# Key projections of a second attention made one stage earlier, stage ends cut into token halves, weight products moved

## The diff under test

Keys of groups 0 and 1 of A2 are projected at the end of T1 and taken there by ScalarE; GpSimd puts them together in A2. A2 then projects six tiles instead of eight, and the query of group 0 comes first. The product that mixes A3's weights starts in F1 (its first step), goes on in T1, and ends in A2's head, in two banks that live from F1 to A2. In F1 the weight products come after the first hidden products. In T1 the statistics, the correction and the sum go by halves. At the ends of the expert stages (M0, M2) and of L1, the last products are made for one half of the tokens and then for the other.

```diff
+            self.key_whole = [sb(f"key_whole{g}", [P, T]) for g in range(self.AHEAD)]
+            self.key_high = [m.sb(f"{kind}_key_high{g}", [P, T], F32R) for g in range(self.AHEAD)]
+            self.keys_projected, self.keys_whole, self.keys_high = \
+                (G.sem(f"cross_keys_{n}") for n in ("projected", "whole", "high"))
...
+    def project_keys(self, pe, ps):
+        pe.wait_ge(self.loaded, self.all_loaded)
+        for g in range(self.AHEAD):
+            pe.matmul(ps[g][:], self.Wk[:, g, :], self.kT[:], start=True, stop=True).then_inc(self.keys_projected, 1)
+    def take_keys(self, act, ps):
+        act.wait_ge(self.made, 3)
+        for g in range(self.AHEAD):
+            act.wait_ge(self.keys_projected, g + 1)
+            act.activation(self.key_whole[g][:], ps[g][:], ACT.Relu, bias=self.kbias[:, g:g + 1])\
+               .then_inc(self.keys_whole, 1)
+            act.wait_ge(self.keys_whole, g + 1)
+            act.activation(self.key_high[g][:], self.key_whole[g][:], ACT.Copy).then_inc(self.keys_high, 1)
...
+    def fold_rest(self, pe, ps):
         pe.matmul(ps[1][:, 0:P], self.wvT[:], self.mix_v[:], start=True, stop=True)
         pe.matmul(ps[1][:, P:2 * P], self.bv_wide[:], self.mix_v[:], start=True, stop=True)
...
+        psR = [m.ps(f"psR{i}", [P, T]) for i in range(BANKS - len(psF))] + list(psF)
+        psC = [m.ps(f"psC{i}", [P, T]) for i in range(BANKS)]
...
+        tiles = [(g, s) for g in range(NG) for s in range(2) if s or not crossed or g >= wts.AHEAD]
+        NB = len(tiles)
+        operands_for = [tiles.index((g, 1)) + 1 for g in range(NG)]
...
+                if lora:
+                    lora.scale_mixed(act, psF)
...
+                def split(n, part, rest, out, side, signal):
+                    pool.tensor_scalar(part.bitcast(F32), part.bitcast(F32), wts.low_mask[:, side:side + 1], None, ALU.mult)\
+                        .then_inc(masked, 1)
+                    pool.wait_ge(masked, n + 1)
+                    pool.tensor_tensor(out, part.bitcast(F32), rest, ALU.add).then_inc(signal, 1)
...
+                def early_operand(g):
+                    pool.wait_ge(wts.keys_high, g + 1)
+                    split(g, wts.key_high[g][:], wts.key_whole[g][:], Kop[g][:], sides[0][3], early_ready)
+                    pool.wait_ge(early_ready, g + 1)
...
+                    early_operand(0)
+                    copy_keys(0)
+                    fill()
+                    early_operand(1)
+                    copy_keys(1)
+                    for n in range(1, NB):
+                        make_operand(n)
+                        g, s = tiles[n]
+                        if s == 0:
+                            pool.wait_ge(op_ready, n + 1)
+                            copy_keys(g)
+                    pool.tensor_tensor(G.X[:], xs[:], xs[:], ALU.add).then_inc(x_kept, 1)
...
+                if lora:
+                    lora.fold_rest(pe, psF)
...
+                    elif lora and n:
+                        pe.wait_ge(lora.made, lora.all_made)
...
-                    if halved and n == NB:
+                    if halved and not crossed and n == NB:
                         turn_max(0)
                     if n == (NB if halved else 2):
                         values()
-                    if n > 2:
-
-                        for _ in range(min(3 if causal else 2, (FIRST if halved else NT * GH) - done)):
+                    if n > (1 if crossed else 2):
+                        for _ in range(min(2 if wts.mixed else 3, (FIRST if halved else NT * GH) - done)):
                             rows(done)
+                            if crossed and done == BATCH + 2:
+                                turn_max(0)
                             done += 1
...
                     take_operand(0)
-                    take_operand(1)
...
+        out_of = lambda x, t: psa[(NCH - 2) % 2][:, t * P:(t + 1) * P] if x == NX - 1 and t > 1 else psY[x % 2][:, t, :]
...
+                def last_outputs():
+                    x, first = NX - 1, first_chunk[NX - 1]
+                    activated.wait(pe, first + 1)
+                    if gated:
+                        weights.second_ready(pe, x)
+                    added.wait(pe, x - 1)
+                    for i in range(2):
+                        for n in range(first, NCH):
+                            activated.wait(pe, n + 1)
+                            for t in leave.tiles(i):
+                                mm = pe.matmul(out_of(x, t), act_[n % RING][:, t * P:(t + 1) * P],
+                                               weights.second(x)[:, n - first, :], start=(n == first and t % 2 == 0),
+                                               stop=(n == NCH - 1 and t % 2 == 1), skip_group_check=True)
+                        mm.then_inc(last_out, 1)
...
+                for r in range(4):
+                    project_outputs(r, 0)
+                    turn_outputs(r + 4)
+                for r in range(4):
+                    project_outputs(r, 1)
+                for half in range(2):
+                    for r in range(4, PAIRS):
+                        project_outputs(r, half)
...
+        psS, psM = psF[0][:, 0:2], psF[1][:, 0:3 * P].rearrange("p (n d) -> p n d", n=3)
...
-                ternary.add_sizes(pe, psS)
-                fourier.tensor(pe, psM, 0)
...
-                fourier.tensor(pe, psM, 1)
+                ternary.add_sizes(pe, psS)
+                fourier.tensor(pe, psM, 0)
...
+                        fourier.tensor(pe, psM, 1)
...
+                lora.fold_rank(pe, psF)
                 leave.tensor(pe, busy=True)
...
-                leave.scalar(act, lambda act: lora.scale_mixed(act, psF))
+                leave.scalar(act, lambda act: cross.take_keys(act, psH))
...
-                lora.fold_rank(pe, psF)
...
+                cross.project_keys(pe, psH)
                 lora.fold_weights(pe, psF)
                 leave.tensor(pe, busy=True)
...
+                def correct(i):
+                    half = leave.half(i)
+                    rooted.wait(dve, i + 1)
+                    dve.scalar_tensor_tensor(out=sh[:, half], in0=mv[:, half, 0], scalar=-1.0, in1=rs[:, half],
+                                             op0=ALU.mult, op1=ALU.mult).then_inc(shifted.sem, 1)
+                    kept.wait(dve)
+                    shifted.wait(dve, i + 1)
+                    for t in leave.tiles(i):
+                        dve.scalar_tensor_tensor(out=G.X[:, t, :], in0=wts.rows[:, 0, :], scalar=sh[:, t:t + 1],
+                                                 in1=G.X[:, t, :], op0=ALU.mult, op1=ALU.add)\
+                            .then_inc(corrected.sem, 1)
...
+                    if t == 2:
+                        correct(1)
                     if t % 2 == 0:
                         projected.wait(dve, t + 2)
+                        corrected.wait(dve, t + 2)
...
+                spread_of(0)
+                lora.mix(dve, psF)
+                correct(0)
+                spread_of(1)
                 leave.vector(dve, add)
```

More of the change, by code:

```diff
@@ L571, in attention_stage @@
         TAKEN = 4 if crossed else 2
-        high = [m.sb(f"high{i}", [P, T], F32R) for i in range(TAKEN)]
+        high = [m.sb(f"high{i}", [P, T], F32R) for i in range(TAKEN - crossed)]
         if crossed:
-            whole = [m.sb(f"whole{i}", [P, T]) for i in range(TAKEN)]
+            whole = [m.sb(f"whole{i}", [P, T]) for i in range(TAKEN - 1)] + wts.key_whole[:1]
+            high += wts.key_high[:1]
         VA = m.sb("VA", [P, NT, H, BLOCK])
@@ L766, in _, with fill @@
-                if crossed:
-                    pool.tensor_tensor(x, xs[:], xs[:], ALU.add).then_inc(x_kept, 1)
-                else:
+                def fill():
+                    for tile in negmax:
+                        last = pool.memset(tile[:].bitcast(F32), 0.0)
+                    if crossed:
+                        last.then_inc(filled, 1)
+                    pool.memset(VA[:, :, :, HD:HD + 1], 1.0)
+                    pool.memset(VA[:, :, :, HD + 1:BLOCK], 0.0).then_inc(filled, 1)
@@ new lines, in make_operand, with copy_keys @@
+                def make_operand(n):
+                    g, s = tiles[n]
+                    pool.wait_ge(high_ready, n + 1)
+                    pool.wait_ge(op_ready, n)
+                    split(n + wts.AHEAD - 1, high[n % TAKEN][:], whole[n % TAKEN][:], sides[s][2][g][:], sides[s][3], op_ready)
+                def copy_keys(g):
+                    for hh in range(GH):
+                        pool.tensor_copy(Kone[g][block(hh), hh, :], Kop[g][block(hh), :]).then_inc(keys_by_pool, 1)
+                        pool.wait_ge(keys_by_pool, GH * (g - (not crossed)) + hh + 1)
@@ new lines, in _ @@
+                if crossed:
+                    early_operand(0)
[5 more added lines that the diff above has]
+                        make_operand(n)
+                        g, s = tiles[n]
+                        if s == 0:
```

(75 more changed lines are left out.)

66 lines of the change are left out of this document (29 added, 37 removed).

## The computation

```python
# third layer norm's input: linear attention, then a feed-forward part with gelu (stages L1, F1)
x = x + _linear_attention(_layernorm(x, ln1_g, ln1_b), Wq, Wk, Wv, Wo)
x = x + gelu(_layernorm(x, ln2_g, ln2_b) @ Wf1) @ Wf2
# ternary weights (stage T1)
h = gelu(x @ absmean(W_fc))
x = _layernorm(x + layernorm(h, ln_w, ln_b) @ absmean(W_proj))
# second attention (stage A2): keys and values are inputs and don't depend on x
q = relu(x @ Wq_w.T + Wq_b)
k = relu(keys @ Wk_w.T + Wk_b)
v = relu(values @ Wv_w.T + Wv_b)
x = _layernorm(x + softmax(q k^T / sqrt(8)) v)       # 16 heads of 8
# third attention (stage A3): low-rank products are added to the weights of q and v
q = q + (q @ a_q) @ b_q * 2
v = v + (v @ a_v) @ b_v * 2
```

## Baseline

| what | value |
|---|---|
| median of 3 runs | 524.08 us (522.41 to 541.6) |
| profiled execution | 522.35 us |
| its span on the slowest core | 520.8 us |
| TensorE busy | 469.8 us, 90% |
| VectorE busy | 295.7 us, 57% |
| ScalarE busy | 236.0 us, 45% |
| GpSimd busy | 136.2 us, 26% |
| stretch of F1, T1 and the head of A2 | 277.8 to 329.0 us |

### Its profile

How to read it: one execution, slowest core, us unless ns; L and a number is a source line. 1 busy time by engine, 2 the same in 40 slices (tenths; PEclk the granted TensorE clock), 3 DMA queues, 4 the chain that set the end, 5 groups by cost and what they waited for, 6 DMA issues and landing times. The chain is left out here.

```text
span 520.8 us, 9875 instructions; the slowest of 8 cores (516.4 to 520.8 us)
## 1 busy us (share of the span) xinstructions
PE 469.8 (90%) x2818; PEld 337.2 (65%) x2818; DVE 295.7 (57%) x723; ACT 236.0 (45%) x459; POOL 136.2 (26%) x155
## 2 busy tenths in 40 slices
PE   3989996999999969999997788899998989899984
PEld 1456654888888847999885573555546965555542
DVE  3466633455345564877527564878814454988614
ACT  1645553232232417555431246466662325666740
POOL 6370001633257031000001416885001014300002
PEclk9999999899999989999998888899998998999996
DMA  4400000513344020000003505000000000000000
GB/s 117 110 3 1 1 2 1 182 47 92 92 127 128 1 56 6 2 2 1 2 1 97 92 0 165 1 1 1 2 1 0 3 1 0 2 2 1 1 2 20
DMA packets 21993, 17.78 MB, mean 34 GB/s; under 512 B 5523, under 2 KB 18340, under 8 KB 21942
## 3 DMA queue, kind: packets, MB, share of 16 engines
q1 hardware_dynamic: 21078, 16.36, 11.9%
q10 hardware_dynamic: 864, 0.79, 0.6%
HBM read 16.88 MB, written 0.26 MB: 33 GB/s over the span
## 5 line engine op out<-in xcount | busy, mean ns | idle before, releaser
L1108 DVE TENSOR_REDUCE A_negmax<-A_psR 128x1 fp32r<-128x512 f32 (+3 forms) x192 | 110.4, 618 | 25.4 <-PE A_psR L894 16.0
L734 ACT ACTIVATE A_PT<-A_psC 128x512 f32<-128x512 f32 (+3 forms) x177 | 88.7, 548 | 53.7 <-PE A_psC L930 31.9
L269 POOL TENSOR_TENSOR g_rstd<-g_spread,g_minus_half 128x2 f32<-128x2 f32 (+1 forms) x18 | 13.3, 741 | 293.7 <-DVE g_spread L221 274.4
L891 PE MATMUL A_psR<-g_Kone,A_Qop 128*128 128x512 f32 (+3 forms) x192 | 79.2, 430 | 4.3 <-DVE A_negmax L1108 1.4
L891 PEld LDWEIGHTS A_psR<-g_Kone,A_Qop 128*128 128x128 f32 x192 | 37.3, 196 | 39.9 <-issue 37.4
L1390 ACT ACTIVATE M_gate<-M_psg,gated_weights_M_b 128x512 f32<-128x512 f32 x36 | 24.8, 688 | 58.0 <-PE M_psg L166 57.5
L930 PE MATMUL A_psC<-A_Qmax,g_Kone 128*128 128x512 f32 x120 | 49.5, 424 | 1.6 <-ACT A_whole L672 1.5
L1613 DVE SCALAR_TENSOR_TENSOR M_act<-M_psa,gated_weights_M_b,M_gate 128x512 f32<-128x512 f32 x36 | 27.0, 750 | 41.0 <-PE M_psY L1459 36.9
L949 PE MATMUL g_psX<-A_PT,A_VA 128*32 128x512 f32 (+3 forms) x384 | 46.0, 551 | 2.9 <-ACT A_PT L734 2.7
L1459 PEld LDWEIGHTS M_psY<-gated_weights_M_W,M_act 128*128 128x128 f32 x288 | 37.2, 191 | 2.9
L1459 PE MATMUL M_psY<-gated_weights_M_W,M_act 128*128 128x128 f32 x288 | 37.4, 274 | 0.0
(11 more groups left out here) (423 smaller groups left out, 993.0 us busy)
## 6 DMA issues: line engine op xcount, KB each, us to landing
gated_weights_M_raw<-L_ffn_We SPq DMA_DIRECT2D x12, 384.0 KB, 3.2
gated_weights_M_W<-L_ffn_We SPq DMA_DIRECT2D x12, 192.0 KB, 4.3
A_raw_weights<-L_ffn_w SPq DMA_DIRECT2D x2, 512.0 KB, 4.5
experts_weights_M_W<-L_ffn_w SPq DMA_DIRECT2D x8, 128.0 KB, 4.2
M_raw_weights<-L_attn_Wq SPq DMA_DIRECT2D x1, 512.0 KB, 6.1
M_raw_weights<-L_attn_Wk SPq DMA_DIRECT2D x1, 512.0 KB, 6.8
M_raw_weights<-L_attn_Wv SPq DMA_DIRECT2D x1, 512.0 KB, 3.7
eed_forward_weights_L_Wo<-L_attn_Wo SPq DMA_DIRECT2D x1, 512.0 KB, 4.4
```

The costliest lines, as they stand in the source:

```text
L734: act.activation(PT[k % PTS][:, hh, 0:N], column_bank(n)[:, 0:N], ACT.Exp).then_inc(exped, 1)
L891: mm = pe.matmul(out[:, 0:N], Qop[g][:, tokens(u)], Kone[g][:, hh, 0:N], start=True, stop=not causal, skip_group_check=True)
L1108: dve.tensor_reduce(negmax[b % 2][:, u, BLOCK * hh:BLOCK * hh + 1], psR[n % BANKS][:, 0:N], AX.X, ALU.max, negate=True).then_inc(maxed, 1)
```

## Measured

Faster: a run takes 1.6% less time than it did.

The changed kernel took 514.93 us (median of 4 runs, 513.36 to 515.47) against 523.64 us for the kernel before on the same chip: ratio 0.9836, 95% interval 0.9803 to 0.987. By the ratio that is 8.6 us less (1.64% of 523.64), inside the forecast range; the time is 0.6 us from the forecast. In some executions the cores of one die run at a lower clock and the time is some per cent longer: the ratios here leave those out (and in the experiments the profiled execution too), the medians don't, so a ratio is not quite the quotient of two medians.

The account below looks back on a forecast made before the run. It took one chain of small steps through the engines, from L1's end to A2's head and at two expert stage ends, as the bound: 0.9 + 2.3 + 1.3 + 1.0 + 1.2 + 0.6 = 7.3 us off about 523, 515.5 us, range 511 to 520.

Parts of the forecast that it names:

- step for A2: A2's head: with only the query projected first, about 4.5 us instead of 5.8 from first projection to first rows; 1.2 us saved.
- F1's order: F1: first hidden product no longer behind weight products and the wait for sizes, 2.7 us; counted as 2.3 us.
- L1's end by halves: End of L1: 16 of the last 32 products come after the first half's sum can start; 0.9 us saved.
- the 0.4 us: F1: VectorE's preparation of signs, ending near F1's end, holds back some of the 2.7 us, leaving 2.3.
- T1: forecast 2.3 us: T1: two savings, 1.3 us for the weight product moved from its head and 1.0 for correction by halves.
- 1.5 us for the weight product: T1's head: first half ready at 295.5 us, TensorE starts at 297.0; 1.5 us, less 0.2 at F1's end.
- 1.3 for correction by halves: T1: third sum, at 309.32 us, would be held only by the last output product near 308.0; 1.3 us.
- The 0.3 us taken off for ScalarE's taking of keys: T1: ScalarE's taking of keys, about 2.6 us, meets the turned tokens and eats 0.3 us.
- Expert stage ends: Ends of M0 and M2: last products made by halves of the tokens bring 0.6 us together.
- the way to a slower kernel: A2: GpSimd's longer order delays rows of groups 0 and 1, ScalarE's work the stage boundary; 9 us lost, 525 us.

## Review

### Why the prediction's sum was right and its step for A2 wrong

**Main cause of the outcome.** The change took 8.6 us (523.64 to 514.93 us, ratio 0.9836), and the two stages that gave most are F1 (19.99 to 16.26 us between GpSimd's second roots at the stage ends) and T1, the ternary stage (18.50 to 15.04 us). In both, products for later weights stood ahead of the first hidden product, which the whole stage waits for. Put back alone, F1's order made F1 18.60 us long and the kernel's ratio 0.9903 (0.9874 to 0.9931, clear of the change's 0.9803 to 0.987; 1.0 us of that loss lies in A2, which took 83.39 us instead of 82.38 with an unchanged program). The first weight product put back alone at T1's head made T1 16.92 us long; the ratio was 0.9883 (0.9835 to 0.9931), not clear of the change's. A2, the second attention, gave 2.2 us back.

**L1's end by halves: forecast 0.9 us, measured 0.97.** The forecast was that the first half's sum need not wait for the last products. It starts at 269.69 us in the changed trace, while they still run (to 271.36); the second half's sums then set the rest. No run undid this alone.

**F1's order: forecast 2.3 us, measured 2.3 by undoing it, of 3.7 us in all.** The forecast let the first hidden product start 2.7 us sooner and took 0.4 off for VectorE's preparation of signs. The start of the first hidden product after the root moved from 6.68 to 3.85 us, which is 2.8 us. No run tested the 0.4 us, and with the order put back the granted clock behind F1's first 8 us fell from 1.00 to 0.92 to 0.94 too, so it is partly luck that the two figures of 2.3 agree. The remaining 1.4 us of F1 were not forecast. Part of them goes with the granted clock (1.00 and 0.50 are its two levels, 2.4 and 1.2 GHz; a value between is a stretch with both), though no run separates it: before the change it was 0.77 to 0.83 in the first 8 us and 0.85 to 0.97 in the rest of F1; after it, the rest is at 1.00 on all cores, and three cores that are at 1.00 from the start took 15.46 to 15.47 us against 16.1 to 16.6 on the five with 0.79 in the head.

**T1: forecast 2.3 us, measured 3.5.** The forecast had 1.5 us for the weight product, 1.3 for correction by halves, and took 0.2 and 0.3 off. The 1.5 us was read on one of two cores whose first hidden product started 3.8 us after F1's second root; on the other six it started after 5.02 us, and on all after 2.49 or 2.50 with the change. At one and the same granted clock of 0.77 in T1's first 15 us, the runs separate the terms: 18.56 us before the change, 16.95 with the product moved but all tiles corrected at once, 15.60 with both (two cores of the run with a fifth buffer in A2, whose T1 is that of the changed kernel). That is 1.6 and 1.35 us, close to the two terms. The changed kernel's own T1 ran at 1.00 on six cores and at 0.89 on two, and took 15.03 to 15.05 us on seven of the eight, 0.56 less than at 0.77; the eighth took 15.96, with GpSimd waiting 2.28 us for a transfer there against 0.53 on core 2. The 0.3 us taken off for ScalarE's taking of keys did not come: before it copies the turned tokens, at 305.94 us, ScalarE waits 1.38 us for TensorE.

And T1's terms don't simply add: at clock 1.00 the run that corrected all tiles at once had T1 at 14.90 us, so the halves were worth nothing there. The mechanism of that term came only at the low clock. The forecast was that by halves the third sum is held by the last output product alone. At 0.77 it is: it starts 0.17 us after that product's end (306.85 against 306.68, core 2 with the fifth buffer). In the changed kernel it starts 1.96 us after it (302.85 against 300.89, core 2), when VectorE has corrected the second half (302.13 to 302.74); it took that half's statistics only from 298.86, behind the mixing of weights and the first half's correction. On seven cores it starts 12.88 to 12.90 us after the root, whether the product ends after 10.93 or 12.46 us.

**A2: forecast -1.2 us, measured +2.2. This is the step that failed, twice.** First, the forecast counted that with the query's projection first, 4.5 us instead of 5.8 would lie between first projection and first rows. So it was, 4.56 us (309.76 to 314.32 on core 2). But the projection itself started later: the rest of the weight products now fills TensorE ahead of it, so that it starts 4.76 us after T1's second root instead of 3.60 and the first rows 9.32 us after it, against 9.44 (medians over the cores 9.30 against 9.91). The granted clock was 0.58 in the 6 us behind 309; on two cores at 1.00 the projection started after 3.54 and 3.56 us and the rows after 7.40 and 7.43, so there the gain on the rows came. It did not help A2, which took 81.89 and 83.33 us on them. Second, and on every core, the forecast followed the rows and not the first score column. That column needs the bank of the sixth projected tile, ScalarE empties that bank into a buffer that GpSimd has to free, and GpSimd's order is now longer: first key, copies, clearing, second key, copies, and only then the query that holds the buffer. The column came 20.92 us after the root instead of 17.62 (20.90 to 21.22 over the cores, against 17.62 to 18.36), with a wait of 3.69 us on TensorE behind one of 5.13 us on ScalarE.

The proof is two runs. With a fifth buffer and nothing else changed, the first column came after 17.08 us (17.08 to 18.22 over the cores) and A2 took 79.75 us instead of 82.38, with every core below every core of the changed kernel. With the weight products taken out of A2's head instead, the first rows came 1.2 us sooner at the median (8.13 us against 9.30), the first column still came after 21.19 to 21.94 us, and A2 took 82.65 us. The forecast had named GpSimd's longer order as the way to a slower kernel, but as a delay of the rows, not of a buffer.

GpSimd's place in this chain also has a price by the step, which no run changed: VectorE puts one tile together in one instruction of 0.75 us, GpSimd in two of 1.57 and 1.27 us. The Trainium skill, GPSIMD Engine Reference, section Engine selection, says that GpSimd is about twice as slow as VectorE for elementwise work with two inputs; this case's trace shows 1.27 against 0.75 us for the two-input instruction, somewhat less than that.

**Expert stage ends: forecast 0.6 us for both, measured 0.75 in M0 and 1.57 in M2.** In M2 the stretch from the last activation to the second root shrank from 7.69 us (418.37 to 426.06, core 0 before) to 7.19 (413.47 to 420.66, core 2 after): 0.5 us, where the halves are. The other 1.0 us lies ahead of that activation (27.12 to 26.10 us from the stage's start); in the first 8 us of that stretch the granted clock was 0.79 before (core 0) and 1.00 after (core 2).

**What stays open.** The sum came within 0.6 us by luck, because errors met: A2 missed by 3.4 us on one side, and F1, T1 and the expert stages gave about 4.3 us more than forecast on the other, alongside a higher clock. Where A2 was shortened by 2.6 us with a fifth buffer, M2 took 35.28 us instead of 33.24, with its clock at 0.79 in the head and 0.96 behind (core 0) where it had been 1.00, and the kernel's ratio was 0.9793 (0.9745 to 0.984), not told apart from 0.9836. Why M2's clock is full on all cores of the changed kernel and not there was not tried. That A2 ends sooner doesn't decide it: one core with the fifth buffer took 78.91 us in A2 and then 33.28 in M2 at 1.00, and with the first weight product back at T1's head one took 82.93 and then 35.27 with 0.79 in the head. With the early keys taken out altogether A2 took 80.01 us, M2 34.34 and the ratio was 0.9797 (0.9735 to 0.9859): the early keys themselves gained nothing that could be measured. Over A2 and M2 together the median core took 115.03 us before, 115.63 with the change, 115.40 with the fifth buffer and 114.14 without the early keys.

### What to carry to other kernels

Look at the head of each stage for work that the stage's own result doesn't need and that stands ahead of the first product everybody waits for; F1 and T1 lost 2.3 and 1.9 us, clock included, when a few short products were put back there. When an engine's order is lengthened, follow every buffer that it frees, not only the values it makes: here the first rows were no later and the first column was 3.8 us late for one buffer; five buffers instead of four cured that stage, though not measurably the kernel. Compare cores at equal clock: 1.8 us read from a core at 1.00 and one at 0.58 was 1.2 us, or nothing, at equal clock. Value a term at the clock that the stage will have after the change, since a term that is worth 1.35 us at one clock was worth nothing at the other.

### What the runs showed of the hardware that was not expected

TensorE's granted clock changed in stages whose work was hardly touched. T1 was at 0.77 in its first 15 us before the change on all eight cores, and after it at 1.00 on six and at 0.89 on two; with one weight product back at its head it was at 0.77 on four and 0.89 on four. M2's head went from 0.79 to 1.00 on all cores with an unchanged program there. In one run the eight cores fell into groups by it: T1 took 14.90 to 14.96 us on five cores and 16.42 to 16.95 on three, with the same program. A saving of 2.6 us in A2 was followed by 2.0 us more in M2 at the median, but not on one of the eight cores (78.91 and then 33.28 us). In A2's head one core held 1.00, after TensorE had idled for 0.29 and 1.20 us before the two groups of products that turn the tokens, and another fell to 0.50 with the same program, after 1.82 and 1.17 us; the first rows then came 7.43 and 9.32 us after the root.
